# Mixture-of-experts kernel: first flush after six groups, last wave for two groups, eight tile offsets a load, ten tile slots

**Profile.** One profiled execution on the slowest core, in us unless ns is written; L12 is line 12 of the kernel. 1 busy time (PEld: TensorE's weight loads), 2 busy tenths in 40 slices (PEclk: granted clock), 3 DMA queues, 4 the chain that ended last, 5 costly groups with the idle time before them and its releaser, 6 DMA issues.

```text
span 446.1 us, 7904 instructions
## 1 busy us (share of the span) xinstructions
PE 368.4 (83%) x2288; PEld 327.5 (73%) x2288; DVE 256.1 (57%) x857; ACT 181.9 (41%) x430; POOL 219.9 (49%) x285
## 2 busy tenths in 40 slices
PE   0267989899879999999899999899989889986740
PEld 0146778778759887888889799698788878885730
DVE  2454587698782757778477967656622222326551
ACT  2244557554652446354655643523322222232110
POOL 7871073746735334844643362634564464545160
PEclk9999999999988999999999999999999999999895
DMA  5893010101412211221112011211333232328952
GB/s 99 211 145 12 1 14 18 57 10 57 79 32 71 64 53 41 56 61 56 39 52 55 27 53 34 85 39 54 91 105 92 86 94 83 97 74 288 335 207 106
DMA packets 30304, 36.06 MB, mean 81 GB/s; under 512 B 6811, under 2 KB 24642, under 8 KB 30264
## 3 DMA queue, kind: packets, MB, share of 16 engines
q1 hardware_dynamic: 22424, 21.85, 17.5%
q0 software_dynamic: 7840, 13.72, 12.3%
HBM read 18.85 MB, written 18.06 MB: 83 GB/s over the span
## 4 chain that ended last, share of the span: by engine, by line
PE 55%; DVE 16%; issue 9%; POOL 8%; ACT 6%; DMA 5%; SPq 1%; POOLq 0%; DVEq 0%; ACTq 0%
PE F L1360 6%; PE F L1362 6%; PE B L1270 4%; PE B L1255 4%; PE F L1341 4%; POOL G L520 3%; PE F L1332 2%; PE F L1333 2%; DMA routed<-HY,IDW 2%; PE A L1360 2%; PE A L1362 2%; POOL dispatched L586 2%; PE B L1360 1%; DMA PT<-routed 1%; PE B L1362 1%
## 5 line engine op out<-in xcount | busy, mean ns | idle before, releaser
L586 POOL DMA_INDIRECT dispatched<-ZD,IDX x64 | 62.0, 969 | 66.9 <-DVE ZD L990 28.2
L601 POOL DMA_INDIRECT routed<-HY,XG x40 | 39.7, 994 | 49.3 <-DVE HY L1066 38.8
L601 POOL DMA_INDIRECT routed<-HY,IDW x38 | 38.2, 1004 | 43.3 <-DVE HY L1066 29.2
L1360 PE MATMUL F<-W,XT 128*128 x208 | 52.2, 333 | 3.7 <-ACT XT L741 2.9
L1362 PE MATMUL F<-W,XT 128*128 x208 | 51.2, 328 | 0.0
L1360 PEld LDWEIGHTS F<-W,XT 128*128 128x128 f32 x208 | 36.1, 193 | 6.1 <-issue 5.8
L1362 PEld LDWEIGHTS F<-W,XT 128*128 128x128 f32 x208 | 37.0, 191 | 0.0
L520 POOL DMA_INDIRECT G<-in_coords,rows x32 | 31.4, 982 | 9.7 <-issue 7.0
L746 ACT ACTIVATE XT<-F 128x512 f32<-128x512 f32 x27 | 16.0, 596 | 39.1 <-PE F L1341 39.1
L1059 DVE TENSOR_SCALAR HY<-F 128x384 f32<-128x384 f32 (+1 forms) x27 | 14.4, 540 | 23.6 <-PE F L1362 23.4
L1066 DVE TENSOR_TENSOR HY<-F,XG 128x384 f32<-128x384 f32 x25 | 13.9, 555 | 24.1 <-PE F L1362 23.9
(11 more groups left out here) (247 smaller groups left out, 1042.1 us busy)
## 6 DMA issues: line engine op xcount, KB each, us to landing
XG<-dispatched SPq DMA_DIRECT2D x78, 97.0 KB, 2.0
out_y<-ACC SPq DMA_DIRECT2D x8, 384.0 KB, 4.0
Fw<-routed SPq DMA_DIRECT2D x4, 384.0 KB, 6.9
Pr<-routed SPq DMA_DIRECT2D x3, 384.0 KB, 4.5
PT<-routed SPq DMA_DIRECT2D x3, 384.0 KB, 6.0
V<-routed SPq DMA_DIRECT2D x3, 384.0 KB, 4.8
Y<-routed SPq DMA_DIRECT2D x3, 384.0 KB, 5.8
dispatched<-ZD,IDX POOLq DMA_INDIRECT x64, 2.5
```

The costliest lines, as they stand in the source:

```text
L586: pool.indirect_dma_start(out=disp, out_offset=bass.IndirectOffsetOnAxis(ap=IDX[g % 2][:, c, r:r + 1], axis=0), in_=ZD[g % 2][:, c, r, :], ...
L601: pool.indirect_dma_start(out=routed, out_offset=bass.IndirectOffsetOnAxis(ap=to, axis=0), in_=HY[ring][:, t, :], in_offset=None, bounds_c ...
L1360: pe.matmul(dst, src[:, t * P:(t + 1) * P], W0f[:, bass.ds(at, D)], start=True, stop=False, skip_group_check=True)
```

**Starting point.**

| | us |
|---|---|
| median of 3 runs | 450.42 (449.66 to 451.44) |
| the profiled execution's own time | 447.84 |
| its span in the trace | 446.1 |
| PE (TensorE) busy | 368.4 (83%) |
| VectorE busy | 256.1 (57%) |
| GpSimd busy | 219.9 (49%) |
| ScalarE busy | 181.9 (41%) |

**Reference program.**

```python
h = _L0_tok_ref(x, basin_coords, proj_w, norm_w)      # gather of 64 values, product, RMS norm
h = h + attn(layernorm(h))                            # softmax attention over 256 tokens, D = 192
...
shared = mlp(x, w_fc_sh, w_proj_sh)                   # square(relu(x @ w)) @ w'
scores = sigmoid(xf @ router_w.T)
_, idx = top_k(scores + balance_bias, 2)
tw = take_along_axis(scores, idx) / (sum + 1e-20)
h = square(relu(einsum('nc,ech->neh', xf, w1)))
y = einsum('neh,ehc->nec', h, w2)
routed = einsum('nec,ne->nc', y, combine)             # combine: tw at the two chosen experts
return shared + routed
```

**Change tried.**

- Waves: four waves of eight full tiles (groups 1 to 4), a flush of groups 0 to 5 in 23 tiles, and a flush of groups 6 and 7 in 23 tiles. The tiles are still 78 in 40 units.
- Fetches of groups 0 to 5 wait for the first flush's last unit (27 in place of 31), those of groups 6 and 7 for the last unit of all.
- Ten slots in place of six: the first four units of the last wave have slots of their own, in buffers that the groups no longer use then.
- TensorE reads eight column offsets of tiles with one call, in place of four with four calls.
- The order of stages on every engine and the use of PSUM bank pairs are new (`AT` and `JOBS`; of `AT` the diff below shows parts of VectorE's and SyncE's lists).

```diff
-WAVES = ((1, 8, False), (2, 8, False), (3, 8, False), (4, 8, False), (5, 8, False), (6, 23, True), (7, 15, True))
+WAVES = ((1, 8, False), (2, 8, False), (3, 8, False), (4, 8, False), (5, 23, True), (7, 23, True))
 KMAX = 24
 
 UNITS = [(w, k, min(2, n - k)) for w, (g, n, flush) in enumerate(WAVES) for k in range(0, n, 2)]
-RING = 6
-
-BATCH_OF = 4
+
+
+RING, LATE = 6, 4
+WAVE7 = min(u for u, (w, k, n) in enumerate(UNITS) if w == len(WAVES) - 1)
+SLOT = [u % RING if u < WAVE7 else RING + u - WAVE7 if u < WAVE7 + LATE else (u - LATE) % RING for u in range(len(UNITS))]
+
+BATCH_OF = 8
 FLUSHES = [w for w, (g, n, flush) in enumerate(WAVES) if flush]
...
     "dve": {
-        "SEL": (67, 92, 118, 147, 186, 210, 233),
+        "SEL": (68, 94, 122, 153, 182, 232),
...
-        "TR": (95, 104, 105, 131, 133, 154, 162, 167, 194, 202, 214, 220, 222, 229, 230, 238, 239, 241, 244, 245,
-            247, 250, 251, 254, 255, 257, 260, 261, 263, 266, 267, 270, 271, 273, 275, 280, 281, 284, 288, 292),
-        "TO": (98, 107, 109, 135, 137, 159, 165, 171, 197, 205, 217, 224, 226, 232, 235, 240, 242, 243, 246, 248,
-            249, 252, 253, 256, 258, 259, 262, 264, 265, 268, 269, 272, 274, 276, 278, 285, 287, 289, 291, 294),
-        "CMB": (277, 279, 282, 283, 286, 290, 293, 295),
+        "TR": (101, 127, 129, 143, 159, 173, 194, 195, 205, 216, 217, 219, 221, 225, 233, 236, 238, 241, 242, 243,
+            247, 248, 250, 253, 254, 257, 258, 260, 261, 265, 266, 269, 271, 274, 277, 282, 284, 286, 289, 290),
+        "TO": (105, 131, 134, 150, 164, 178, 197, 199, 208, 218, 220, 222, 224, 230, 237, 239, 240, 244, 245, 246,
+            249, 251, 252, 255, 256, 259, 262, 263, 264, 267, 268, 273, 276, 279, 281, 285, 287, 288, 291, 292),
+        "CMB": (270, 272, 275, 278, 280, 283, 293, 294),
...
     "sp": {
         "LOAD": (0, 1, 2, 3, 4, 5, 6, 7, 8, 9, 10, 11, 12, 13, 14, 15, 16, 17, 18, 19, 20, 21, 22, 23, 24, 25, 26,
-            27, 28, 29, 30, 31, 32, 33, 34, 35, 36, 40, 41, 44),
-        "FETCH": (37, 38, 39, 43, 46, 48, 50, 54),
-        "STORE": (42, 45, 47, 49, 51, 52, 53, 55),
+            27, 28, 29, 30, 31, 32, 33, 34, 35, 36, 40, 49, 51),
+        "FETCH": (37, 38, 39, 42, 44, 46, 52, 53),
+        "STORE": (41, 43, 45, 47, 48, 50, 54, 55),
...
-FLUSHED = 31
+FLUSHED = 27
...
-        XG = [sb(f"XG{i}", [P, 2, WD]) for i in range(RING)]
-        HY = [sb(f"HY{i}", [P, 2, D]) for i in range(RING)]
+        XG = [sb(f"XG{i}", [P, 2, WD])[:, :, :] for i in range(RING)]
+        XG += [ZD[0][:, c, 2 * h:2 * h + 2, :] for c in range(2) for h in range(2)]
+        HY = [sb(f"HY{i}", [P, 2, D])[:, :, :] for i in range(RING)] + [two(t) for t in (Z0, Z1, U0, U1)]
...
         def scattered(u):
 
-            return sum(16 * UNITS[v][2] for v in range(u % RING, u + 1, RING))
+            return sum(16 * UNITS[v][2] for v in range(u + 1) if SLOT[v] == SLOT[u])
+
+        def before_in_slot(u):
+            return max((v for v in range(u) if SLOT[v] == SLOT[u]), default=None)
...
-                if u >= RING:
-                    sp.wait_ge(s_scat[u % RING], scattered(u - RING))
+                v = before_in_slot(u)
+                if v is not None:
+                    sp.wait_ge(s_scat[SLOT[v]], scattered(v))
                 for t in range(n):
                     row = sp.value_load(SEL[0:1, w, 0, k + t:k + t + 1], min_val=0, max_val=JUNK)
-                    sp.dma_start(XG[u % RING][:, t, :], disp[bass.ds(row, P), :]).then_inc(s_xg[u % RING], 16)
+                    sp.dma_start(XG[SLOT[u]][:, t, :], disp[bass.ds(row, P), :]).then_inc(s_xg[SLOT[u]], 16)
...
-                if g == 0 or g == STEPS - 1:
+                if g == 0 or g == WAVES[FLUSHES[-2]][0] + 1:
                     done = len(UNITS) - 1 if g else FLUSHED
-                    for v in range(done - RING + 1, done + 1):
-                        sp.wait_ge(s_scat[v % RING], scattered(v))
+                    for v in range(done + 1):
+                        if SLOT[v] not in SLOT[v + 1:done + 1]:
+                            sp.wait_ge(s_scat[SLOT[v]], scattered(v))
...
             def tile_relu(u):
                 k, m = PAIR_OF["T", u], UNITS[u][2]
                 dve.wait_ge(s_mult[k], FILLS[u] + 1)
-                if u >= RING:
-                    dve.wait_ge(s_scat[u % RING], scattered(u - RING))
-                dve.tensor_scalar(HY[u % RING][:, 0:m, :], two(PAIRS[k][1])[:, 0:m, :], 0.0, None, ALU.max).then_inc(s_mread[k], 1)
+                v = before_in_slot(u)
+                if v is not None:
+                    dve.wait_ge(s_scat[SLOT[v]], scattered(v))
+                if SLOT[u] >= RING:
+                    dve.wait_ge(s_sd[1], STEPS)
+                dve.tensor_scalar(HY[SLOT[u]][:, 0:m, :], two(PAIRS[k][1])[:, 0:m, :], 0.0, None, ALU.max).then_inc(s_mread[k], 1)
...
                 w, first, m = UNITS[u]
                 if first % BATCH_OF == 0:
                     pe.wait_ge(s_sel, w + 1)
-                    for t in range(first, min(first + BATCH_OF, WAVES[w][1])):
-                        columns[w, t] = pe.value_load(SEL[0:1, w, 1, t:t + 1], min_val=0, max_val=NE * 2 * D)
-                pe.wait_ge(s_xg[u % RING], scattered(u))
+                    some = range(first, min(first + BATCH_OF, WAVES[w][1]))
+                    _, values = nc.values_load_multi_w_load_instructions(
+                        SEL[0:1, w, 1, first:some.stop], engines=(mybir.EngineType.PE,), min_val=0, max_val=NE * 2 * D,
+                        skip_runtime_bounds_check_because="a count of experts, 0 to 8, times the columns of one")
+                    columns.update(zip([(w, t) for t in some], values))
+                pe.wait_ge(s_xg[SLOT[u]], scattered(u))
                 cleared("T", u, 0)
-                turn(u, XG[u % RING])
+                turn(u, XG[SLOT[u]])
```

More of the change, by code:

```diff
@@ L51 @@
     "pe": {
[3 rows of a table removed]
[3 rows of a table added]
         "QK": (
[3 rows of a table removed]
-        ),
[8 rows of a table removed]
-        "RANK": (31, 52, 73, 103, 129, 168, 194, 222),
[9 rows of a table removed]
[3 rows of a table added]
+        ),
[8 rows of a table added]
+        "RANK": (34, 54, 75, 100, 133, 160, 194, 222),
[9 rows of a table added]
     },
     "act": {
[4 rows of a table removed]
[4 rows of a table added]
         "QK": (
[3 rows of a table removed]
-        ),
-        "V": ((13, 27, 50, 75, 104, 134, 160, 185), (14, 32, 55, 78, 105, 135, 164, 188)),
-        "EXP": ((15, 37, 60, 83, 106, 136, 168, 189), (17, 38, 61, 84, 107, 140, 169, 190)),
[6 rows of a table removed]
-        "SQS": ((36, 59, 82, 109, 132, 167, 192, 212), (40, 63, 86, 114, 133, 171, 195, 213)),
[4 rows of a table removed]
[3 rows of a table added]
+        ),
+        "V": ((13, 28, 53, 76, 100, 130, 159, 180), (15, 34, 57, 80, 105, 135, 162, 183)),
+        "EXP": ((14, 32, 55, 78, 104, 133, 161, 182), (17, 38, 60, 83, 108, 137, 164, 185)),
[6 rows of a table added]
+        "SQS": ((39, 62, 85, 110, 141, 166, 194, 210), (42, 64, 87, 112, 146, 169, 195, 211)),
[4 rows of a table added]
     },
@@ L104 @@
         "TAB": 0,
-        "WEI": ((3, 9, 31, 56, 81, 125, 157, 176), (1, 8, 29, 54, 80, 122, 155, 174)),
[3 rows of a table removed]
+        "WEI": ((3, 10, 31, 55, 81, 109, 137, 167), (1, 8, 28, 52, 78, 106, 136, 165)),
[3 rows of a table added]
         "QK": (
[3 rows of a table removed]
-        ),
[5 rows of a table removed]
[3 rows of a table added]
+        ),
[5 rows of a table added]
         "ROUTE": (
[3 rows of a table removed]
-        ),
-        "SR": (40, 65, 89, 121, 145, 184, 213, 234),
-        "LOC": (41, 66, 91, 117, 146, 185, 209, 231),
-        "SA": ((44, 69, 96, 124, 149, 189, 215, 236), (46, 70, 97, 127, 150, 190, 216, 237)),
-        "SEL": (67, 92, 118, 147, 186, 210, 233),
[4 rows of a table removed]
-        "CMB": (277, 279, 282, 283, 286, 290, 293, 295),
[3 rows of a table added]
+        ),
+        "SR": (41, 66, 92, 120, 154, 184, 211, 229),
+        "LOC": (42, 67, 93, 121, 152, 181, 209, 231),
+        "SA": ((45, 69, 95, 123, 160, 186, 213, 234), (46, 70, 96, 124, 162, 188, 214, 235)),
+        "SEL": (68, 94, 122, 153, 182, 232),
[4 rows of a table added]
+        "CMB": (270, 272, 275, 278, 280, 283, 293, 294),
     },
@@ L135 @@
         "GATHER": (
[4 rows of a table removed]
-        ),
[L141 to L145, removed]
-        "DISP": (
[8 rows of a table removed]
[4 rows of a table added]
+        ),
+        "NUM": (8, 15, 42, 56, 73, 90, 107, 121),
+        "RMS": (11, 20, 28, 45, 62, 79, 95, 110),
+        "LN": (12, 21, 29, 46, 63, 81, 96, 111),
+        "LN2": (22, 37, 55, 72, 91, 106, 122, 132),
+        "DBL": (25, 39, 58, 76, 94, 108, 123, 134),
+        "DISP": (
[8 rows of a table added]
         ),
-        "SCAT": (72, 76, 77, 95, 96, 108, 110, 112, 125, 127, 136, 139, 140, 142, 145, 151, 152, 153, 154, 155,
```

(31 more changed lines are left out.)

**Effect.** Run time went down by 6.3%.

| | before | changed |
|---|---|---|
| median, us | 450.93 | 423.91 |
| ratio (95% interval) | | 0.937 (0.930 to 0.945) |
| own time of the profiled execution / its span, us | 447.84 / 446.1 | 420.66 / 418.9 |
| last product of TensorE ends at, us | 431.0 | 399.7 |
| from there to the end of the span, us | 15.1 | 19.2 |

One of the changed kernel's four executions (428.37 us) was in the chip's slower state and counts in the median but not in the ratio, which compares the fast ones alone.

What follows compares the result with a forecast made beforehand. TensorE was taken to bound the kernel up to about 400 us, then the order of the tail. The terms -6 - 4 - 3 + 4 = -9 us gave 441 us from 450.4 us, range 433 to 448.5 us.

Steps and rivals of the forecast that it cites:

- The reading of offsets: TensorE's waits for its own issue ahead of tile transposes, from 230 us on: fewer offset batches save about 6 us.
- half as many batches, if one call with eight costs about what four cost now: TensorE's offset loads: assumed call cost under which halving the batches saves about 6 of 11.5 us waited.
- The stall in the tail: TensorE at 415 to 420 us and just after: 2.3 us idle plus 1.7 us of slow clock, together 4 us saved.
- this stall would hide: Tail transfers should hide: flush ends twelve units ahead of the end instead of eight, nine units' loads precede the fetches.
- The delay of GpSimd's late scatters: GpSimd's scatters in the tail, bunched by the stall up to 434.93 us, shrink by about 3 us.
- the second group's fetch in the tail: After the last scatter groups 6 and 7 both wait; the second adds about 4 us.
- The way to a slower kernel: Offset call costs the same per value, first combines still wait, second tail fetch adds 4 us: 454 us; slower: chance 0.08.

**Why the prediction missed the size.**

The direction was right: 27 us less came, 9 us less was forecast, 441 us with a range down to 433 us. The main cause of the measured outcome is the way TensorE reads its tile offsets: with that part alone the kernel took 436.6 us against 451.4 us, 14.8 us less, and taking it out of the changed kernel cost 16.3 us. With the old offset reads and new waves, order and slots the kernel took 440.2 us, 11.2 us less than before. So 11 to 13 us belong to waves, order and slots together.

- The reading of offsets was forecast at -6 us, on the step "half as many batches, if one call with eight costs about what four cost now". This step failed, and first in its condition: the call with eight took 672 ns, while four single reads cost 4 x 467 = 1868 ns and, with the gaps between them, held TensorE's queue for 2.5 us. The step halved the number of stops where the change took away the stops themselves, and it counted only those after 230 us. With one call for four offsets the kernel took 436.9 us, the same as with eight: the batch size brings nothing that can be measured. What counts is the queue's time: 298 + 151 + 18 ns for each of 78 offsets before, 672 ns for eight after. 78 single loads without the 151 and 18 ns of checks already gave 439.3 us, three quarters of the gain. TensorE's idle time by issue at tile transposes was 15.4 us before and 0.3 us with the new reading alone: all of it went, and not half.
- The stall in the tail was forecast at -4 us, from 2.3 us of idle time and 1.7 us of half clock between 415 and 425 us. VectorE's list puts combines, which wait for fetches, ahead of tiles that are ready. This mechanism is real: with the combines behind the last tile, the old waves' TensorE ended 4.5 us earlier. But the term was too small and the window too narrow: between 400 and 425 us TensorE was idle for 6.3 us and lost 1.7 us to the clock, and the stall does not stay that size once TensorE arrives earlier. With the new reading alone one wait of 4.9 us for a tile stood in the tail, and 6.8 us at half clock began in it. Waves, order and slots gave 11.2 us without the new reading and, next to the kernel with the new reading alone, 12.7 us with it, although they made the stretch behind TensorE's last product longer. TensorE itself gained more: in the traces its last product came 13.3 us earlier by them with the old reading (431.0 to 417.7 us) and 19.6 us earlier with the new one (419.3 to 399.7 us).
- That this stall would hide was argued from the twelve units that are left after the flush and from their loads ahead of the fetches. It came so: TensorE worked 12.7 of the 15 us in which the DMA engines were full. But that holds only with the ten slots: with six the changed kernel took 447.0 us, and TensorE stood 16.7 us in waits for VectorE. Ten slots in the old waves brought nothing (436.0 us). The slots are a condition of the new waves, not a gain by themselves, and the forecast gave them no number.
- The order of the group phase was not in the sum. TensorE's idle time between 100 and 350 us is 12.2 us in the old order (with the new reading and ten slots) and 6.0 us in the new; with the old reading it is 18.3 us and 12.1 us, the same 6 us apart, and with six slots in the new order 5.8 us, so neither the reading nor the slots make this difference. No run changed the order without the waves, so it is read from traces and not shown by an experiment.
- Half clock outside the tail was not in the sum either. Before, the clock fell to half at 130.9 us, in a wait of 2.25 us behind the first offsets, and stayed there up to 137.7 us, which cost about 2.9 us; the changed kernel has no such stretch while TensorE works at its tiles, but one in the starting phase that cost 1.7 us and that the kernel before has not. The traces of the other kernels have stretches of half clock in yet other places, and there is one trace of each, so what the edit does to the clock is not shown.
- The delay of GpSimd's late scatters was forecast to shrink by 3 us, and the second group's fetch in the tail to add 4 us. The delay did not shrink: the last one starts 5.4 us after TensorE's last product, 3.9 us before the change. The second group added 2.6 us from the last scatter on. Together the tail grew by 4.1 us where +1 us was forecast.
- The way to a slower kernel, the same cost for every offset in the new call, is refuted by the rows: four offsets in 333 ns, eight in 656 to 672 ns, against 467 ns for each single one with its check.

What stays open: how the 11 to 13 us divide between the earlier flush and the new order. With the combines moved behind the last tile, the old arrangement's TensorE ended 4.5 us earlier but still 12 us later than the changed kernel's; the traces put 5.5 us of that into idle time from 100 to 350 us and about 3.4 us into clock.

**What to carry to other kernels.**

Count the queue's own instructions where an engine waits "for issue": here a value read into a register held TensorE's queue for 298 ns of load and 169 ns of bounds check and assertion. With 2.5 us of this in a row TensorE ran dry for about 1 us at 15 of 20 places, with 1.4 us for about 0.5 us at 7 of them, and with 0.33 us at none. Read several values with one load, and leave the check out where the range of the values is known. Price a stall in the tail over its whole length and for the case that the engine arrives there earlier, since fixed transfers then leave a longer wait; and treat buffers and order as one: slots alone gave nothing (436.0 against 436.6 us), and the changed kernel without them lost 23 us.

**What the runs showed of the hardware.**

- A load of several registers from SBUF by TensorE's queue is far from proportional at first: 298 to 304 ns for one value, 333 ns for four; from there to 656 to 672 ns for eight it doubles. The Trainium skill's page "Runtime: NRT & Kernel Launch", section "Instruction fetch mechanics", gives about 200 ns a register even in bulk, in a passage on loads by the runtime; here one register from SBUF cost 298 ns and four cost 83 ns each, and for such loads the measurement decides.
- The register operations of one bounds check took 151 ns, half of a load, and its assertion 18 ns; leaving them out was worth 11.4 us over 78 values.
- The clock can fall to half around a short wait: at 130.9 us in the wait of 2.25 us behind the first offsets, for 6.8 us, and with the new reading alone at 398.4 us in the wait of 4.9 us in the tail, for 6.8 us. Not every such wait does it: before the change a wait of 2.47 us up to 412.3 us left the clock full, and one of 2.39 us up to 420.1 us was followed by half clock from 421.0 us on. The changed kernel kept full clock from 43.6 us to its last product.
